# Output projection from fp16 halves, its weight's maximum found in the gate, and a shorter lead

## What was changed

In the gate: the lead goes from 4 to 3 tiles. The output weight's chunks are loaded to a spare region and VectorE takes their maximum too. The maximum over partitions is no longer taken by GpSimd: the four maxima per partition go out to DRAM, come back broadcast to all partitions, and VectorE reduces them.

In the linear part: the raw output weight is loaded in eight chunks into `o_s`, which is free in turn 0, and is split there into fp16 halves in `wo_sb` by ScalarE (high), and GpSimd and VectorE (low). In every later turn `o_s` is split in 32 pieces of two rows, high by ScalarE, low by VectorE, into a ring of four buffers (32 buffers in the last turn). TensorE multiplies the high half of `o_s` by both halves of the weight (256 columns) and its low half by the high one (128 columns). Two pieces follow each of q4 to q7, three each of v0 to v7. `finish_output` adds the two sums; in the last turn VectorE does it. `x_back` has one buffer instead of two.

```
-LEAD = 4
+LEAD = 3
...
+            wo_flat = lin_wo.rearrange("(p k) n -> p (k n)", p=P)
+            for j in range(WO_PEAKS):
+                if j:
+                    sp.wait_ge(wo_peak_ready, j)
+                sp.dma_start(lin_raw[:, 0:SPLIT], wo_flat[:, j * SPLIT:(j + 1) * SPLIT]).then_inc(wo_part_in, 16)
+            sp.wait_ge(top_ready, 1)
+            sp.dma_start(tops, w_top[:, :]).then_inc(tops_out, 16)
+            sp.wait_ge(tops_out, 16)
+            sp.dma_start(every_top, tops.rearrange("p n -> (p n)").partition_broadcast(P)).then_inc(tops_in, 16)
...
-                if s == SCALE_STEP:
-                    pool.wait_ge(top_ready, 1)
-                    nc.gpsimd.partition_all_reduce(all_top[:, :], w_top[:, :], P, REDUCE_MAX).then_inc(all_top_ready, 1)
...
-                if is_tile(s + 3):
-                    floor_norms(s + 3)
+                if is_tile(s + LEAD - 1):
+                    floor_norms(s + LEAD - 1)
...
-                if is_tile(s + 4):
-                    add_parts(s + 4)
+                if is_tile(s + LEAD):
+                    add_parts(s + LEAD)
...
+            def find_wo_peak(j):
+                dve.wait_ge(wo_part_in, (j + 1) * 16)
+                nc.vector.tensor_reduce(w_peak[:, SPLITS + j:SPLITS + j + 1], lin_raw[:, 0:SPLIT], AX_X, ALU.max,
+                                        apply_absolute_value=True).then_inc(wo_peak_ready, 1)
...
             def choose_scales():
...
+                dve.wait_ge(tops_in, 16)
+                nc.vector.tensor_reduce(all_top[:, :], every_top.rearrange("p (a n) -> p n a", n=4), AX_X, ALU.max) \
+                    .then_inc(all_top_ready, 1)
...
+    Y_AFTER = {}
+    piece = 0
+    for unit in [("q", g) for g in range(KSUM_AFTER, NG)] + [("v", g) for g in range(NG)]:
+        count = 2 if unit[0] == "q" else 3
+        Y_AFTER[unit] = range(piece, piece + count)
+        piece += count
...
+        def finish_output(engine, queue, c):
+
+            bias = bo_sb[:, :].unsqueeze(1).broadcast_to([P, 2, DIM])
+            engine.tensor_tensor(y_sb[:, :, :], y_sb[:, :, :], y_low[:, :, :], ALU.add).then_inc(y_chain, 1)
+            queue.wait_ge(y_chain, nth(c, 3))
+            engine.tensor_tensor(y_sb[:, :, :], y_sb[:, :, :], bias, ALU.add).then_inc(y_chain, 1)
...
+            def low_wo(c):
+                pool.wait_ge(wo_high, 2 * c + 2)
+                nc.gpsimd.tensor_tensor(wo_chunk(c, LOW), wo_raw(c), wo_chunk(c, HIGH), ALU.subtract).then_inc(wo_low, 1)
...
+            def high_wo(c):
+
+                act.wait_ge(wo_in[c], 2 * 16)
+                nc.scalar.activation(wo_chunk(c, HIGH), wo_raw(c), ACT.Identity, scale=w_scale[:, 3, 0:1]).then_inc(wo_high, 1)
+                if c < BY_POOL:
+                    nc.scalar.activation(wo_raw(c), wo_raw(c), ACT.Identity, scale=w_scale[:, 3, 0:1]).then_inc(wo_high, 1)
+
+            def high_o(c, piece):
+
+                if piece == 0:
+                    act.wait_ge(taken["out"], done("out", c + 1, NO - 1))
+                    if c == TURNS - 1:
+                        act.wait_ge(filled["v"], done("v", TURNS - 1, NG - 1))
+                spent = nth(c, Y_PIECES, piece) - o_buffers(c)
+                if c < TURNS - 1 and spent > 0:
+                    act.wait_ge(y_step, spent)
+                nc.scalar.activation(o_half(c, piece, HIGH), o_piece(piece), ACT.Copy).then_inc(o_high, 1)
...
+            def low_o(c, piece):
+                dve.wait_ge(o_high, nth(c, Y_PIECES, piece))
+                nc.vector.tensor_tensor(o_half(c, piece, LOW), o_piece(piece), o_half(c, piece, HIGH), ALU.subtract) \
+                    .then_inc(o_low, 1)
...
-                for j in range(piece * Y_PIECE, (piece + 1) * Y_PIECE):
-                    for u in range(2):
-                        rows = slice(u * HALF, (u + 1) * HALF)
-                        last = nc.tensor.matmul(psum[:, Y_BANK + u, 0:DIM], o_s[rows, j, :], wo_sb[rows, j, :],
-                                                start=(j == 0), stop=(j == LD - 1))
...
+                pe.wait_ge(o_low, nth(c, Y_PIECES, piece))
+                for row in range(Y_PIECE):
+                    j = piece * Y_PIECE + row
+                    for part, halves in ((HIGH, 2), (LOW, 1)):
+                        for u in range(2):
+                            rows = slice(u * HALF, (u + 1) * HALF)
+                            last = nc.tensor.matmul(psum[:, Y_BANK + u, 0:halves * DIM].rearrange("p (a n) -> p a n", n=DIM),
+                                                    o_half(c, piece, part)[rows, row * WT:(row + 1) * WT],
+                                                    wo_halves(j)[rows, 0:halves, :], start=(j == 0 and part == HIGH),
+                                                    stop=(j == LD - 1 and part == LOW))
+                last.then_inc(y_step, 1)
```

More of the change, by code:

```diff
@@ L7 @@
 FP16 = mybir.dt.float16
-REDUCE_MAX = bass.bass_isa.ReduceOp.max
 I32 = mybir.dt.int32
@@ L238, in gate_branch @@
         lin_parts = lin_raw[:, :].bitcast(FP16)
-        w_peak, w_top, all_top = sb("w_peak", [P, SPLITS]), sb("w_top", [P, 3]), sb("all_top", [P, 3])
-        peak_ready, top_ready, all_top_ready = sem("peak_ready"), sem("top_ready"), sem("all_top_ready")
+        WO_PEAKS = SPLITS // 3
+        w_peak, w_top, all_top = sb("w_peak", [P, SPLITS + WO_PEAKS]), sb("w_top", [P, 4]), sb("all_top", [P, 4])
+        tops = nc.dram_tensor("tops", (P, 4), FP32).ap()
+        every_top = lin_raw[:, 0:P * 4]
+        wo_part_in, wo_peak_ready = sem("wo_part_in"), sem("wo_peak_ready")
+        peak_ready, top_ready, tops_out, tops_in, all_top_ready = (sem(n) for n in (
+            "peak_ready", "top_ready", "tops_out", "tops_in", "all_top_ready"))
         scale_step, high_ready, low_ready = sem("scale_step"), sem("high_ready"), sem("low_ready")
@@ L274, in gate_branch @@
         SCALE_STEP = PEAK_STEP + SPLITS
+        WO_PEAK_STEPS = [SCALE_STEP - 2 * n for n in range(WO_PEAKS, 0, -1)]
         SPLIT_STEPS = [s for s in range(SCALE_STEP + 1, TILES + 2) if s % UT]
@@ L843, in _ @@
                     find_peak(s - PEAK_STEP)
+                if s in WO_PEAK_STEPS:
+                    find_wo_peak(WO_PEAK_STEPS.index(s))
                 if s == SCALE_STEP - 1:
@@ L855, in _ @@
                     inverse_sums(s + 1, 0)
-                if is_tile(s + 4):
-                    sine_part(s + 4, 0)
+                if is_tile(s + LEAD):
+                    sine_part(s + LEAD, 0)
                 if is_tile(s + 1):
                     inverse_sums(s + 1, 1)
-                if is_tile(s + 4):
-                    sine_part(s + 4, 1)
+                if is_tile(s + LEAD):
+                    sine_part(s + LEAD, 1)
                 if s == -LEAD:
@@ L1131, in linear_branch @@
 def linear_branch(nc, keep, x, wo, bo, out):
-    xn_t, gate, ident, psum = (keep[n] for n in ("xn_t", "gate", "ident", "psum"))
+    xn_t, gate, ident, w_scale, psum = (keep[n] for n in ("xn_t", "gate", "ident", "w_scale", "psum"))
     lin_parts = keep["lin_w"][:, :].bitcast(FP16)
+    lin_spare = lin_parts[:, 2 * 3 * LIN:2 * (3 * LIN + SPLIT)]
     PASSES = [(HIGH, HIGH), (HIGH, LOW), (LOW, HIGH)]
@@ L1137, in linear_branch @@
     GH = LH // NG
-    Y_PIECES = 4
-    Y_PIECE = LD // Y_PIECES
+    Y_PIECE = 2
+    Y_PIECES = LD // Y_PIECE
+    WO_CHUNK = 8
+    WO_CHUNKS = LD // WO_CHUNK
+    BY_POOL = WO_CHUNKS // 2
     Y_BANK = 6
@@ L1151, in linear_branch @@
     Y_SLOT = 3
+    Y_AFTER = {}
[4 more added lines that the diff above has]
+        piece += count
+    assert piece == Y_PIECES
     PER = {"k": NG, "ksum": 1, "q": NG, "v": NG, "out": NO}
@@ L1185, in linear_branch @@
             k_parts.append(part.rearrange("p (n s) -> p n s", s=2 * WT))
-        wo_in = sem("lin_wo_in")
-        x_back_in = [sem(f"x_back_in{n}") for n in range(2)]
+        wo_in, bias_in = [sem(f"lin_wo_in{c}") for c in range(WO_CHUNKS)], sem("lin_bo_in")
+        x_back_in = sem("x_back_in")
+        wo_high, wo_low, wo_low_too = sem("wo_high"), sem("wo_low"), sem("wo_low_too")
+        o_high, o_low, y_step = sem("o_high"), sem("o_low"), sem("y_step")
         filled = {kind: sem(f"{kind}_filled") for kind in PER}
@@ L1192, in linear_branch, with wo_raw, wo_both, wo_chunk @@
         denom_ready, act_denom_ready, recip_ready = sem("denom_ready"), sem("act_denom_ready"), sem("recip_ready")
-        y_filled, y_taken, y_chain = sem("y_filled"), sem("y_taken"), sem("y_chain")
+        y_taken, y_chain = sem("y_taken"), sem("y_chain")
         o_ready, stored = sem("o_ready"), sem("stored")
         block = ctx.enter_context(nc.Block())
+        def wo_raw(c):
+            return o_s[:, c * WO_CHUNK:(c + 1) * WO_CHUNK, :].rearrange("p j n -> p (j n)")
+        def wo_both(c):
+            return wo_sb[:, c * WO_CHUNK:(c + 1) * WO_CHUNK, :].rearrange("p j n -> p (j n)").bitcast(FP16)
+        def wo_chunk(c, part):
+            return wo_both(c)[:, part * SPLIT:(part + 1) * SPLIT]
```

(124 more changed lines are left out.)

40 lines of the change are left out of this document (22 added, 18 removed).

## The program it belongs to

```
xn = layernorm(x)                                   # x: 4 x 512 x 128
# linear attention over the 64 heads of each token
q, k, v = relu(xn @ Wq) / 8, relu(xn @ Wk), xn @ Wv     # each 64 heads x 64
out = (q @ (k^T v)) / (q . k.sum(heads) + eps)
s = out.reshape(4096) @ Wo + bo                     # Wo: 4096 x 128
# gate: two layers of windowed attention (window 64, 8 heads) and a gated MLP
g = silu(ffn(xn))
return x + s * g
```

## Baseline

| | us |
|---|---|
| median of 3 runs (lowest to highest) | 939.83 (937.04 to 940.46) |
| the profiled execution | 940.17 |
| its span | 938.3 |
| TensorE (PE) busy | 844.2 (90%) |
| VectorE (DVE) busy | 562.1 (60%) |
| ScalarE (ACT) busy | 435.2 (46%) |
| GpSimd (POOL) busy | 378.3 (40%) |

### Its profile

One profiled execution on the slowest core, in us unless ns is written; L12 is line 12 of the kernel. 1 busy time (PEld: TensorE's weight loads), 2 busy tenths in 40 slices (PEclk: granted clock), 3 DMA queues, 4 the chain that ended last, 5 costly groups with the idle time before them and its releaser, 6 DMA issues.

```text
span 938.3 us, 36900 instructions
## 1 busy us (share of the span) xinstructions
PE 844.2 (90%) x16904; PEld 650.1 (69%) x16904; DVE 562.1 (60%) x965; ACT 435.2 (46%) x987; POOL 378.3 (40%) x465
## 2 busy tenths in 40 slices
PE   2488889999779999987879999999999999999986
PEld 1244555555445555553678998989999899998986
DVE  7868868888658878764628165371644716447161
ACT  1268658787568888773232414133141331413310
POOL 6566655666355756520004216061160612507000
PEclk9789979999979999999999999999999999999999
DMA  7003300000000000000530000000000000000000
GB/s 230 1 2 136 135 1 2 2 1 2 1 1 2 1 2 1 2 2 0 122 75 4 3 9 10 4 15 4 15 4 4 15 3 15 4 3 15 3 10 8
DMA packets 12523, 20.39 MB, mean 22 GB/s; under 512 B 3236, under 2 KB 11216, under 8 KB 11728
## 3 DMA queue, kind: packets, MB, share of 16 engines
q1 hardware_dynamic: 12368, 18.03, 6.6%
HBM read 16.98 MB, written 1.05 MB: 19 GB/s over the span
## 4 chain that ended last, share of the span: by engine, by line
PE 48%; DVE 1%; issue 1%; POOL 0%; ACT 0%; POOLq 0%; DVEq 0%
PE psum L1406 19%; PE psum L1458 13%; PE psum L1415 9%; PE psum L1444 7%; PE psum L1430 1%; DVE k_acc L1322 1%; DVE o_s L1360 0%; DVE recip L1352 0%; DVE v_s L1338 0%; ACT denom L1290 0%; POOLq L1160 0%; POOL y_sb L1256 0%; POOL y_sb L1254 0%; ACT y_sb L1297 0%; DVEq L1321 0%
## 5 line engine op out<-in xcount | busy, mean ns | idle before, releaser
L1406 PE MATMUL psum<-xn_t,lin_w 128*64 128x128 f16 x6144 | 177.6, 219 | 5.7 <-issue 5.6
L1406 PEld LDWEIGHTS psum<-xn_t,lin_w 128*64 128x64 f16 x6144 | 172.6, 110 | 10.3 <-issue 7.3
L1338 DVE TENSOR_TENSOR v_s<-psum,k_sum 128x1024 f32<-128x1024 f32 x64 | 78.4, 1225 | 139.1 <-PE psum L1406 134.0
L1247 POOL TENSOR_TENSOR k_acc<-k_acc,v_s 128x1024 f32<-128x1024 f32 x49 | 115.9, 2366 | 92.2 <-ACT v_s L1277 87.1
L1458 PE MATMUL psum<-wo_sb,o_s 64*128 64x128 f32 x2048 | 122.1, 275 | 1.8 <-DVE o_s L1360 1.8
L1458 PEld LDWEIGHTS psum<-wo_sb,o_s 64*128 64x128 f32 x2048 | 116.6, 188 | 5.0 <-DVE o_s L1360 1.9
L1254 POOL TENSOR_TENSOR y_sb<-y_sb,bo_sb 128x256 f32<-128x256 f32 x8 | 5.8, 728 | 271.5 <-ACT y_sb L1297 271.5
L530 ACT ACTIVATE prob<-psum,negmax,rn 128x128 f32<-128x128 f32 x256 | 113.1, 465 | 3.9 <-POOL negmax L411 2.7
L1283 ACT ACTIVATE q_s<-psum 128x1024 f32<-128x1024 f32 x64 | 65.5, 1023 | 75.5 <-PE psum L1406 75.5
L1415 PE MATMUL psum<-xn_t,lin_w 128*128 128x256 f16 x768 | 95.4, 276 | 1.0 <-PEq L174 1.0
L1360 DVE TENSOR_TENSOR o_s<-psum,recip 128x512 f32<-128x512 f32 x128 | 88.4, 691 | 4.4
(11 more groups left out here) (150 smaller groups left out, 1280.1 us busy)
## 6 DMA issues: line engine op xcount, KB each, us to landing
wo_sb<-in_L_attn_Wo SPq DMA_DIRECT2D x2, 2048.0 KB, 17.8
lin_w<-in_L_attn_Wq SPq DMA_DIRECT2D x1, 2048.0 KB, 7.6
lin_w<-in_L_attn_Wk SPq DMA_DIRECT2D x1, 2048.0 KB, 13.1
lin_w<-in_L_attn_Wv SPq DMA_DIRECT2D x1, 2048.0 KB, 17.5
wqkv_sb<-in_L_ffn_wqkv SPq DMA_DIRECT2D x2, 768.0 KB, 5.6
lin_w<-in_L_attn_x SPq DMA_DIRECT2D x2, 512.0 KB, 6.2
lin_w<-rotary SPq DMA_DIRECT2D x1, 1024.0 KB, 7.4
x_back<-in_L_attn_x SPq DMA_DIRECT2D x8, 128.0 KB, 2.2
```

The source lines that it names most:

```text
L1247: nc.gpsimd.tensor_tensor(k_acc[:, :, :], k_acc[:, :, :], k_parts[n], ALU.add).then_inc(k_added, 1)
L1338: nc.vector.tensor_tensor(v_s[:, :, g * GH:(g + 1) * GH], by_head("v", g).rearrange("p n s -> p s n"), k_sum[:, :].unsqueeze(2).broadcast_ ...
L1406: last = nc.tensor.matmul(by_head(kind, g)[h * HALF:(h + 1) * HALF, n, :], weight(WEIGHT[kind], i, a), xn_t[:, b, t, h, :], start=(k == 0) ...
```

## On the chip

| us | before | after |
|---|---|---|
| median of 4 runs (lowest to highest) | 940.14 (937.04 to 946.83) | 915.64 (913.36 to 916.91) |
| the profiled execution / its span | 940.17 / 938.3 | 913.36 / 911.5 |
| TensorE, VectorE, ScalarE, GpSimd busy | 844.2, 562.1, 435.2, 378.3 | 825.7, 663.9, 536.5, 391.4 |

The account below looks back on a forecast made before the run. TensorE was taken as the gate's steady limit and full in the linear part; 10 + 4 - 2 + 23 - 3 - 2 = 30 us faster, 940 - 30 = 910 us, range 893 to 926.

Parts of the forecast that it names:

- maximum over partitions without GpSimd: Gate: a 2 KB round trip through DRAM and a VectorE step replace GpSimd's reduction; 10 us gained.
- lead of three tiles: Gate: a lead of three tiles drops one filling step, with some of its work moving elsewhere; 4 us gained.
- more reductions on VectorE in the gate: Gate: five more reductions of about 1.2 us each on VectorE; perhaps 2 us lost.
- turns 1 to 7: Linear part: fp16 halves save 4 us a turn, 3.3 us taken after VectorE's splits; 23 us gained in seven turns.
- turn 0: Linear part, first turn: waits for chunks of the weight and their split on ScalarE; 3 us lost.
- last turn: Linear part, end: paced by ScalarE's copies at 0.47 us each, 15 us for 32; 2 us lost.
- The worry about VectorE: Value phase: VectorE's scaling and three splits take 2.4 us per group, as long as TensorE's 1.39 + 1.05 us.
- two losses that did not come: Linear part: 3 us lost in its first turn to weight loading and splitting, 2 us in its last to ScalarE's copies.

## Review

### Why the prediction was right, and which terms were not

The forecast was 910 us, 30 us faster, as a sum of gains in the gate and in the linear part; the kernel took 915.64 us, 24.5 us less by the medians (26.8 us by the traced spans, since the profiled execution after the change was the fastest of its four). Two causes carry it, both forecast, of about the same worth. **The output projection in fp16 halves needs less of TensorE, which is full in the linear part:** this alone, with the maxima that it needs, made the kernel 12.6 us faster (by the two traces 19.6 us in the linear part less 4.6 us for the maxima, some of it clock). **A step less in the filling of the gate's pipeline and the maximum over partitions without GpSimd** gave the other 13.6 us, 6.3 and 7.2 us one after the other.

For the halves: with the fp32 projection cut into the same twelve visits a turn took 60.52 us, and with the fp16 halves 56.07 us: 4.45 us less a turn, 31 us in seven turns. In the last turn, where the projection runs alone, it went from 14.56 to 10.90 us, at a granted clock of 1.00 in both.

The trace of the changed kernel shows who paces the value phase:

```profile
585.22 1.16 PE L1593 MATMUL psum<-wo_sb,lin_w 64*128 64x256 f16 x24
585.33 1.23 DVE L1445 TENSOR_TENSOR v_s<-psum,k_sum 128x1024 f32<-128x1024 f32 x1 [0.33 <-PE psum L1539]
585.76 1.08 ACT L1395 ACTIVATE lin_w<-o_s 128x256 f16<-128x256 f32 x3 [1.48 <-PE psum L1593]
...
586.31 1.53 PE L1539 MATMUL psum<-xn_t,lin_w 128*64 128x128 f16 x48
586.47 1.09 DVE L1481 TENSOR_TENSOR lin_w<-o_s,lin_w 128x256 f16<-128x256 f32 x3
```

From the third group of the phase on VectorE stands 0.33 us and ScalarE 1.48 us waiting for TensorE, and TensorE waits for neither until the end of the turn (0.32 us, for VectorE's last scaling).

Point by point (measured as the difference of the traced stretches):

| term | forecast, us | measured, us |
|---|---|---|
| maximum over partitions without GpSimd | -10 | -9.7 |
| lead of three tiles | -4 | -6.1 |
| more reductions on VectorE in the gate | +2 | +4.6 |
| turns 1 to 7 | -23 | -13.4 |
| turn 0 | +3 | -3.2 |
| last turn | +2 | -3.0 |
| lower clock at the end of the gate, other steps | none | +3.4, +0.7 |
| sum | -30 | -26.8 |

The sum came out closer than its terms: turns 1 to 7 gave 9.6 us less than forecast and the gate 4.8 us less, while turn 0 and the last turn gave 11.2 us more. That these errors cancel is luck, and part of it is only the place where the clock fell.

**Turns 1 to 7: the step that failed.** The forecast took 4 us a turn for the matmuls and 0.7 us off for VectorE's splits in the value phase, 3.3 us in all; it was 1.9 us. The 4 us were about right: with as many visits of TensorE to the output projection in both, the halves save 4.45 us a turn. The worry about VectorE was not: the splits cost TensorE nothing but 0.32 us at the end of each turn. What was left out is the change from four long visits a turn to twelve short ones. The fp32 kernel with twelve visits and no other edit took 962.24 us for 941.77 us: 2.55 us a turn for eight more visits, 0.32 us each. With the fp16 projection in eight visits the kernel took 910.88 us; a turn was 0.46 us shorter, or, less TensorE's waits in both, an estimated 0.21 us for each visit saved. So a turn gained 4.45 us and gave 2.55 us back, 17.9 of 31 us in seven turns; by the smaller price of the fp16 visits it is an estimated 1.7 of 3.6 us a turn. That the two kinds of work differ was to be read in the trace of before, the price was not: matmuls on tiles of 128 rows by 64 columns alternate with such on 64 rows by 128 columns. "TensorEngine Tiling (Array Packing)" of the Trainium skill (Key Properties) says that a change of the tiling mode drains TensorE; the runs here show a cost of 0.2 to 0.3 us for going to the other form and back. Whether it is the drain or something else at the change was not tried apart.

**The gate.** The forecast gave 10 us for the maximum over partitions without GpSimd, and named GpSimd's wait for its configuration. Taking it off GpSimd shortened its step from 24.24 to 14.57 us. The wait before the reduction, 5.59 us in the kernel before, was the smaller half: GpSimd also stood still for 7.14 us behind it. With the reduction put back alone the step was 23.58 us again, GpSimd idle 5.50 us before the reduction and 7.02 us after it. In time that was worth less: 919.02 us for 915.64 us, and 929.20 us for 921.98 us where the lead was four in both. In the first pair the difference lies in stretches of lower granted clock elsewhere, which cost the changed kernel more (2.3 us in an earlier step of the gate, 3.4 us at its end); why the clock fell there is open. The lead was worth more than forecast: with four tiles again 921.98 us, 6.3 us more, the whole of a filling step and not a part of it. The four maxima of the output weight lengthened their steps by 1.13 us each, close to the 1.21 us that one takes; the forecast took less than half for them.

**Turn 0 and the last turn: two losses that did not come.** In the last turn the forecast let ScalarE pace the 32 pieces at 0.47 us, the time of an eviction of that size from PSUM. From SBUF and back to back they took 9.91 us, 0.31 us each, so VectorE's 10.82 us and TensorE's 10.90 us went side by side with them. In three of the five kernels with fp16 halves TensorE took 12.3 to 12.4 us for it, at a clock of 0.86 or 0.87; the changed kernel's trace has no such fall. In turn 0 TensorE did wait for ScalarE, 0.85, 0.99 and 0.42 us, about what was feared; but pauses of 3.63 and 1.95 us for which the trace of before names nothing but issue became one of 1.31 us, and the k projections took 10.64 us for 12.31 us at a higher clock (1.00 where it was 0.74 over 6 us). The clock is not the change's gain, since it fell just ahead of them instead; that the shorter pauses come from the change was not shown.

### What to carry to other kernels

Where an engine is full, cut the work it does before anything else, but count the visits as well as the matmuls: here each time that TensorE left projections of one array form for another form and came back cost 0.2 to 0.3 us, and eight more visits a turn ate about half of what fewer passes gave. A ring of buffers too small for a long visit is paid in this way; the ring of four here already allowed eight visits for twelve, and a larger one was not tried. A rare cross-partition operation on GpSimd is to be priced by the idle time around it, before and behind (some 13 us here), not by its own 0.4 us.

### What the runs showed of the hardware that was not expected

- GpSimd stands still behind the cross-partition reduction as well, 7.02 us and 7.39 us in the two runs that put it back, longer than the 5.50 and 5.74 us before it. The trace of the kernel before already has it, 7.14 us behind and 5.59 us ahead.
- The granted clock falls in different places of the same program. From the last score reduction to the linear part the same instructions took 46.89 us at 1.00 in the kernel before and 50.26 us at 0.93 in the changed one; the kernel before had its fall just behind, in the first k projections (0.74 over 6 us). In the changed kernel TensorE was at 1.00 (2.4 GHz) and busy 4.33 us of the 6 us before the fall; in the one with the lead of four the same place fell to 0.50 (1.2 GHz) for 6 us. The last turn's projection of the same 256 records took 10.90 us at 1.00 and 12.39 us at 0.87 in two of the fp16 kernels. Such falls move single profiles by 1.5 to 3.4 us each, as much as the smaller terms of the sum.
